# A normalisation step of an interleaved attention kernel is applied two slots later

## What was changed

The last prep step (number 9: the reciprocal root spread over the partitions by four small matmuls, which VectorE then multiplies into the batch and conditions with gamma and beta) is issued in slot 46 where it was in slot 44. The rounding of the result to its high half on ScalarE follows in slot 52 where it was in 50, and the low half on VectorE in slot 53 where it was in 51.

```diff
-PREP_AT = [4, 7, 9, 11, 13, 18, 27, 30, 41, 44]
+PREP_AT = [4, 7, 9, 11, 13, 18, 27, 30, 41, 46]
 SUM_AT = [14, 23, 37]
 SQUARE_AT = [21, 35]
-HIGH_AT = 50
+HIGH_AT = 52
```

## The program it belongs to

```python
# layer 2, per batch
out = (input - mean) * rsqrt(var + 1e-5) * weight + bias      # "first norm" of the prep
out = out + tar_bias
x   = out * weight + bias
# layer 3
rms = x * rsqrt(mean(x * x) + 1e-6)                           # "second norm" of the prep
a   = gamma * rms + beta
q, k, v = split(a @ W_q.T), split(a @ W_k.T), split(a @ W_v.T)
attn = softmax(scale * q @ k^T)                               # 16 heads of 32
x = x + alpha * (attn @ v) @ W_o.T
x = x + alpha2 * (silu(n(x) @ gate_w.T) * (n(x) @ hidden_w.T) @ out_w.T + out_b)   # FFN
```

## Baseline

| what | value |
|---|---|
| time, median of 3 (lowest to highest) | 2875.81 us (2875.76 to 2883.39) |
| profiled execution: its time / its span | 2879.42 us / 2877.6 us |
| mean granted TensorE clock | 0.976 |
| TensorE matmul busy | 2724.1 us, 95% |
| VectorE busy | 1771.4 us, 62% |
| ScalarE busy | 1339.0 us, 47% |
| GpSimd busy | 786.0 us, 27% |

### Profiler output for the unedited kernel

One profiled execution on the slowest core, in us unless ns is written; L12 is line 12 of the kernel. 1 busy time (PEld: TensorE's weight loads), 2 busy tenths in 40 slices (PEclk: granted clock), 3 DMA queues, 4 the chain that ended last, 5 costly groups with the idle time before them and its releaser, 6 DMA issues. The chain is left out here.

```text
span 2877.6 us, 44072 instructions
## 1 busy us (share of the span) xinstructions
PE 2724.1 (95%) x17908; PEld 1332.3 (46%) x17938; DVE 1771.4 (62%) x2464; ACT 1339.0 (47%) x1810; POOL 786.0 (27%) x437
## 2 busy tenths in 40 slices
PE   7999999999998878999999999999999999999999
PEld 3544454444444334445445444444444444544544
DVE  5778778778776584663664565466466366465432
ACT  4233333333332385465366267357446537637521
POOL 0400000000001131354155056146235416606511
PEclk9999999999999868999999999999999999999999
DMA  6545444354783503324422622622432352262232
GB/s 213 180 146 172 141 145 159 123 170 161 223 258 114 154 1 91 115 74 116 134 77 86 168 74 67 176 74 81 132 118 76 106 149 74 71 165 67 67 117 88
DMA packets 181578, 354.23 MB, mean 123 GB/s; under 512 B 46592, under 2 KB 104064, under 8 KB 175104
## 3 DMA queue, kind: packets, MB, share of 16 engines
q1 hardware_dynamic: 181376, 351.41, 39.1%
HBM read 280.05 MB, written 54.53 MB: 116 GB/s over the span
## 5 line engine op out<-in xcount | busy, mean ns | idle before, releaser
L1651 PE MATMUL ps_f<-f_hi,ring 128*128 128x512 f16 x2048 | 652.6, 381 | 9.5 <-DVE f_lo L2136 9.5
L1543 POOL TENSOR_TENSOR split_p<-prob,split_p 128x1024 f16<-128x1024 f32 x240 | 518.4, 2160 | 380.5 <-ACT split_p L1842 379.7
L2052 DVE TENSOR_REDUCE q_max<-ps_s 128x1 f32<-128x512 f32 x490 | 333.2, 686 | 152.4 <-PE ps_s L1659 151.5
L545 PE MATMUL ps_u<-h_hi,up_hi 128*128 128x512 f16 x1024 | 389.7, 381 | 16.0 <-DVE h_lo L775 12.4
L1833 ACT ACTIVATE prob<-ps_t 128x512 f32<-128x512 f32 x491 | 289.9, 593 | 227.2 <-PE ps_t L1675 219.3
L1651 PE MATMUL ps_f<-f_lo,ring 128*128 128x512 f16 x1024 | 390.3, 381 | 0.0
L547 PE MATMUL ps_u<-h_hi,up_lo 128*128 128x512 f16 x1024 | 389.8, 381 | 0.0
L546 PE MATMUL ps_u<-h_lo,up_hi 128*128 128x512 f16 x1024 | 389.8, 381 | 0.0
L1528 POOL TENSOR_TENSOR g_lo<-g,g_hi 128x512 f16<-128x512 f32 x128 | 148.8, 1163 | 741.8 <-ACT g_hi L1870 741.8
L1651 PE MATMUL ps_f<-g_hi,ring 128*128 128x512 f16 x1024 | 325.6, 378 | 0.0
L1651 PEld LDWEIGHTS ps_f<-f_hi,ring 128*128 128x128 f16 x2048 | 200.6, 98 | 258.2 <-issue 15.8
(11 more groups left out here) (282 smaller groups left out, 4413.7 us busy)
## 6 DMA issues: line engine op xcount, KB each, us to landing
ring<-in_hyper SPq DMA_DIRECT2D x128, 512.0 KB, 4.5
ring<-split_gh SPq DMA_DIRECT2D x128, 512.0 KB, 3.3
ring<-split_attn SPq DMA_DIRECT2D x64, 512.0 KB, 4.3
ring<-split_out SPq DMA_DIRECT2D x64, 512.0 KB, 3.8
qs<-split_p SPq DMA_DIRECT2D x96, 128.0 KB, 4.5
ks<-split_p SPq DMA_DIRECT2D x96, 128.0 KB, 4.6
x_next<-in_x SPq DMA_DIRECT2D x8, 1024.0 KB, 6.9
ring<-in_up SPq DMA_DIRECT2D x16, 512.0 KB, 4.8
```

The lines of the kernel that those rows point to most:

```text
L545: nc.tensor.matmul(bank, hi, h0_hi[:, c, :], start=(c == 0), stop=False)
L1543: nc.gpsimd.tensor_tensor(p_lo[:, h % 2, two, :], prob[:, two, :], p_hi[:, h % 2, two, :], ALU.subtract)\
L1651: mm = nc.tensor.matmul(ps_f[:, bank, :], lo if term == 2 else hi, r_lo if term == 1 else r_hi, start=(q == 0), stop=(q == count - 1))
L2052: nc.vector.tensor_reduce(q_max[:, gp % 2, qb, r:r + 1], ps, AX.X, ALU.max)\
```

## On the chip

The kernel needs nearly the same time, 0.45% more.

The changed kernel takes 2890.28 us (median of 6), the kernel before 2878.79 us (median of 6, measured beside it). The medians are 11.5 us apart. The ratio is 1.0045, with a 95% interval of 1.0035 to 1.0055, which is 13 us (0.0045 x 2879). The forecast was 8.5 us faster, with 2877 us as the top of its range. The profiled execution has a span of 2889.3 us, 11.7 us more than the 2877.6 us of before. Its mean clock is again 0.976, and TensorE is 2728.1 us busy (94%), 4 us more.

The account below looks back on a forecast made before the run. The prediction took TensorE, 95% busy, as the bound, so its standstills count. Five steps gaining 3.9 - 0.7 - 1.5 = 1.7 us each made 8.5 us off 2875.8; it forecast 2867.5 us, range 2859 to 2877.

Parts of the forecast that it names:

- The turn's wait goes away: Slot 44: the second pass's wait for the prep's bank disappears, 2.25 us in each of six steps, 13.5 us in all.
- Short waits come back at the turn: At the turn, shorter waits for the row maximum's bank and the score tile behind it return, together 0.7 us.
- The row maximum's bank: At the turn, the pass meets a wait for this bank once the long wait is gone, estimated at 0.4 us.
- The wait for ScalarE: At the turn, the score tile behind the pass waits for ScalarE to empty the first pass, up to 0.9 us.
- The low clock behind the turn's wait: Right behind the slot 44 standstill the granted clock falls, losing 1.7 us in five of six steps; the change removes this.
- Slot 30 stands to slots 31 and 32 in just this way: Slot 46's cost modelled on slot 30: 0.4 us for the bank and 1.0 us for the negatives, together 1.5 us.
- The other side: Slots 46 to 48: longer VectorE queue, TensorE waits 3 us for negatives, clock falls there; near 2882 us; slower, chance 0.12.
- the likely case: A step with the clock loss gains 3.9 - 0.7 - 1.5 = 1.7 us, one without it nothing; 8.5 us in all.
- The rounding two slots later costs nothing: Rounding of the prep result, issued two slots later, should cost nothing.

## Afterwards

### Why the prediction was wrong

The kernel's loop goes through its batches in steps of 90 slots. The change moves the last prep step (a normalisation of the next batch: small matmuls on TensorE, then on VectorE a multiply and four "conditioning" operations) from slot 44, which it shared with the "turn" (two passes that transpose attention output), to slot 46. In slot 47 VectorE writes the negatives of the row maxima, and TensorE reads them in slot 48.

**The main cause.** The kernel got slower because TensorE now waits 3.4 us in each of six steps for the negatives, which stand on VectorE behind the moved prep step: 20.5 us of new waits for 13.5 us removed. With only the conditioning put behind the negatives on VectorE, and the prep step still in slot 46, the new wait was gone and the kernel took 2862.06 us, 16 us less than the kernel before; the changed kernel took 2890.28 us. About half of the wait is not VectorE's work at all: its last operation there needs 0.17 us and took 1.97 us beside a GpSimd subtraction (the low half of the softmax weights). With that subtraction held back until the negatives were written, the wait fell from 3.42 to 1.62 us and the kernel took 2873.72 us.

**The turn's wait goes away, 2.25 us a step.** Right: 13.5 us of it are no longer in the trace.

**Short waits come back at the turn, put at 0.7 us.** About right in size, not in kind. The row maximum's bank cost 0.34 us a step, and the score tile behind the pass started 0.27 us late (0.49 us behind it, where before 0.22). The wait for ScalarE did not grow (5.1 us in all before, 5.0 after). When slot 45 began, TensorE was 2.53 us ahead of where it had been (2435.37 against 2427.90, with 10.00 us between the row maxima of slot 44 in the two traces).

**The low clock behind the turn's wait, five of six steps, 1.7 us each.** Right as a reading of the kernel before: 8.5 us by the granted clock. What failed is the tacit step that the change takes this away for good. The new standstill of 3.4 us brought the low clock back, in all six steps and for 11.9 us. With that standstill shortened to 1.6 us, by GpSimd's subtraction held back, the clock stayed at 1.00. The Trainium skill (TensorE: Matmul & The Clock Gate, Part 1: The HAM clock gate) names two states of the clock, 1.2 and 2.4 GHz. The trace agrees: in step 6 the 512-column matmuls from 1.5 us behind the wait's end came 0.43 us apart, and those before the wait and from 2453 us on 0.22 us apart.

**"Slot 30 stands to slots 31 and 32 in just this way": 1.5 us.** This is the step that failed. The prediction took what the prep step would cost in slot 46 from the kernel's other norm, applied in slot 30. The slots are alike in their order of work and not in what GpSimd does in them. At slot 30 the wait for the negatives is 1.0 us, at slot 46 it is 3.4 us. Of the 2.4 us between them, 1.8 us are the 16-element operation blocked behind GpSimd's subtraction (shown by holding that one back). Behind slot 30 it ran free, just ahead of GpSimd; VectorE and then GpSimd in the kernel before, step 6:

```profile
2393.34 1.92 DVE L2025 TENSOR_SCALAR xa<-xa,w,tar 128x512 f32<-128x512 f32 x4
2396.29 0.17 DVE L2065 SCALAR_TENSOR_TENSOR neg_max<-q_max,neg_max 128x16 f16<-128x16 f32 x1
```

```profile
2391.29 2.13 POOL L1543 TENSOR_TENSOR split_p<-prob,split_p 128x1024 f16<-128x1024 f32 x1
2396.47 2.13 POOL L1543 TENSOR_TENSOR split_p<-prob,split_p 128x1024 f16<-128x1024 f32 x1 [3.05 <-ACT split_p L1842]
```

The other 0.6 us go with the four conditioning operations: 2.63 us for 1.92, with GpSimd making an FFN tile's low half (2442.52 to 2443.67) beside them. All of that is in the first of the four, 1.26 us where the others took 0.54. Behind slot 30 GpSimd had ended its work at 2393.42 and stood idle while VectorE conditioned from 2393.34 on. No run held that GpSimd operation back alone, so this part is read off the traces; with the conditioning issued later, when GpSimd stood idle, the four took 1.91 us. The PSUM bank that the multiply has to empty before a score tile can use it again cost 0.65 us for 0.43, because slot 47 has 8 matmuls to cover it where slot 31 has 9. In all the return was 4.1 us a step where I had put 1.5, plus the clock.

The warning stood in the trace of before, in slot 47 itself, VectorE and then GpSimd:

```profile
2434.83 1.98 DVE L2065 SCALAR_TENSOR_TENSOR neg_max<-q_max,neg_max 128x16 f16<-128x16 f32 x1
```

```profile
2434.63 2.16 POOL L1543 TENSOR_TENSOR split_p<-prob,split_p 128x1024 f16<-128x1024 f32 x1 [7.60 <-ACT split_p L1842]
```

TensorE's row pass behind them:

```profile
2437.26 0.39 PE L1666 MATMUL ps_s<-ident,neg_max 128*8 128x128 f16 x4
```

There too the operation was blocked, until 2436.81, but TensorE came to the negatives only at 2437.26 and did not wait, so it cost nothing. I took the operation's usual time in place of the one it had in this slot.

**The other side, as the prediction named it.** It had VectorE's queue longer than at slot 30, TensorE waiting 3 us for the negatives and the clock falling there, with 2882 us. The wait and the clock came out so, at 3.4 us and 2890 us. The reason named did not: what made the queue longer was GpSimd beside it, not the FFN's gates in it. The time was priced too low even by the prediction's own terms: 3.0 us for the negatives, 0.4 for the bank and 0.7 at the turn against 2.25 gained is 1.85 us a step, and a sixth fall of the clock adds 1.7 us, so 2875.8 + 6 x 1.85 + 1.7 = 2888.6 us. I gave slower by over 0.3% a chance of 0.12; it deserved far more, since the margin of the likely case was 1.7 us a step, less than the 1.8 us that one blocked operation costs. (The likely case's own sum, 2875.8 - 8.5, is 2867.3 us and not 2867.5; nothing hangs on it.)

**The rounding two slots later costs nothing.** Right: with the rounding alone put back to slots 50 and 51 the kernel took 2893.72 us, no faster than the changed kernel, and waits for row maxima rose from 4.5 to 8.6 us.

The sum for step 6, in the time by which the changed kernel's TensorE is ahead at the start of a slot: slot 45, +2.5 us; slot 46, +4.2 (the clock did not fall behind the turn); slot 47, +3.3 (the prep step's matmuls have moved there); slot 48, +2.5; slot 49, behind the 3.4 us, -1.0; slot 50, behind the low clock, -2.7. Some slots on the rounding's move gives 0.6 us of it back, which leaves 2.1 us in step 6. Over the six steps it is 13.8 us.

### What to carry to other kernels

When an operation is moved to another slot, price what stands behind it in that slot by the durations that those very operations have there, not by their usual ones: an operation that is blocked free of cost today is the first to cost something when the queue ahead of it grows. A twin elsewhere in the kernel is a good model only if the engines that are not in the change, here GpSimd, do the same beside it. And ask first which of the moved operations the critical consumer needs at all: moving the bank's release early and leaving the conditioning until after the negatives was worth 16 us, where moving both cost 11.5 us (differences of medians).

### What the runs showed of the hardware

A VectorE operation on 16 elements a partition, with both of its tensor inputs in SBUF, took 0.17 us alone and 1.97 us when GpSimd's subtraction of 1024 elements had started 0.2 us ahead of it; it ended 0.04 us behind that subtraction. It took 1.97 us in each of the six steps. Held apart by a semaphore, both ran at their usual times (0.18 and 2.14 us). The Trainium skill (SBUF — State Buffer, Who interferes with whom) says that a VectorE instruction with two SBUF inputs contends with a GpSimd instruction that reads SBUF, and that whoever issues first keeps the other out until it ends; the trace agrees, to the 0.04 us.

The granted clock fell to its lower level (1.2 GHz) behind TensorE's standstills of 2.2 us at the turn in five of six steps, behind those of 3.4 us in all six (and in all six again with the rounding put back), and behind none of the six of 1.6 us. By the windows a fall lost about 1.7 us, once 3.4 us. In this kernel a wait as long as the first two therefore has to be priced with the clock in it.
